# Building the experts' one-hot slot matrices on GpSimd, one token tile at a time

**Profile.** How to read it: one execution, slowest core, us unless ns; L and a number is a source line. 1 busy time by engine, 2 the same in 40 slices (tenths; PEclk the granted TensorE clock), 3 DMA queues, 4 the chain that set the end, 5 groups by cost and what they waited for, 6 DMA issues and landing times.

```text
span 744.1 us, 13333 instructions
## 1 busy us (share of the span) xinstructions
PE 630.1 (85%) x4880; PEld 562.8 (76%) x4880; DVE 488.1 (66%) x1258; ACT 372.9 (50%) x857; POOL 281.8 (38%) x293
## 2 busy tenths in 40 slices
PE   1429989799899746749899999798999999999994
PEld 1428866569898532438788888698999999999993
DVE  3357969675612887575777775388478677786762
ACT  0016887783532548365666543442256556565541
POOL 2535334353400515013332433201244666666533
PEclk9857999999999956669999999889999999999998
DMA  7910000206000290300000002103066767788843
GB/s 209 213 47 4 2 2 1 96 1 192 1 1 1 74 217 1 116 1 5 3 5 3 4 7 85 48 1 118 18 257 182 254 186 245 229 195 259 185 112 68
DMA packets 30412, 67.89 MB, mean 91 GB/s; under 512 B 6890, under 2 KB 20755, under 8 KB 28011
## 3 DMA queue, kind: packets, MB, share of 16 engines
q0 software_dynamic: 13200, 48.20, 22.6%
q1 hardware_dynamic: 17147, 18.84, 9.5%
HBM read 60.90 MB, written 6.61 MB: 91 GB/s over the span
## 4 chain that ended last, share of the span: by engine, by line
PE 47%; DVE 6%; ACT 2%; issue 2%; POOL 1%; POOLq 0%; DVEq 0%; ACTq 0%
PE bank L1861 10%; PE bank L1821 4%; PE bank L1824 4%; PE bank L1825 4%; PE bank L1823 4%; PE bank L1822 4%; PE bank L1741 3%; PE bank L1677 2%; PE bank L1720 2%; DVE amx L2434 1%; PE bank L1697 1%; PE bank L1727 1%; PE bank L1639 1%; PE bank L1703 1%; DVE big L2440 1%
## 5 line engine op out<-in xcount | busy, mean ns | idle before, releaser
L2509 DVE TENSOR_SCALAR big<-bank 128x256 f32<-128x256 f32 (+1 forms) x126 | 52.1, 414 | 55.0 <-PE bank L1825 54.8
L1274 ACT ACTIVATE big<-bank 128x256 f32<-128x256 f32 (+1 forms) x126 | 47.6, 379 | 50.6 <-PE bank L1825 50.6
L798 POOL TENSOR_TENSOR big<-big,arc 128x423 f32<-128x423 f32 (+1 forms) x48 | 37.8, 816 | 77.4 <-DVE arc L2454 77.4
L825 POOL DMA_INDIRECT total<-big,goal x32 | 53.6, 1674 | 24.4 <-issue 17.7
L1821 PE MATMUL bank<-x_lead,w_lead 128*128 128x256 f32 x192 | 56.4, 294 | 0.1
L1824 PE MATMUL bank<-x_both,w_lead 128*128 128x256 f32 x192 | 54.4, 283 | 0.0
L1825 PE MATMUL bank<-x_both,w_rest 128*128 128x256 f32 x192 | 54.1, 282 | 0.0
L1823 PE MATMUL bank<-x_lead,w_rest 128*128 128x256 f32 x192 | 54.0, 281 | 0.0
L1822 PE MATMUL bank<-x_rest,w_lead 128*128 128x256 f32 x192 | 54.0, 281 | 0.0
L2520 DVE SCALAR_TENSOR_TENSOR big<-big 128x256 f32<-128x256 f32 (+1 forms) x126 | 50.3, 410 | 0.0
L832 POOL DMA_INDIRECT big<-x_rows,origin x32 | 33.4, 1045 | 41.0 <-DVE goal L2566 23.2
(11 more groups left out here) (530 smaller groups left out, 1988.8 us busy)
## 6 DMA issues: line engine op xcount, KB each, us to landing
big<-in_patches SPq DMA_DIRECT2D x1, 1536.0 KB, 8.1
areg<-in_e_gate_up SPq DMA_DIRECT2D x1, 1536.0 KB, 6.5
shared_lead<-in_e_gate_up POOLq DMA_DIRECT2D x1, 1536.0 KB, 6.9
wreg<-in_ffn_w SPq DMA_DIRECT2D x1, 1152.0 KB
ffw_lead<-in_ffn_w POOLq DMA_DIRECT2D x1, 1152.0 KB, 7.1
out<-total SPq DMA_DIRECT2D x2, 423.0 KB
wreg<-in_in_w SPq DMA_DIRECT2D x2, 419.0 KB, 8.5
wreg<-in_in_w SPq DMA_DIRECT2D x4, 209.5 KB, 9.5
```

Of the source, the lines that this page charges most:

```text
L825: pool.indirect_dma_start(out=total, in_=YS[:, j % 2, q * D:(q + 1) * D], in_offset=None, out_offset=bass.IndirectOffsetOnAxis(ap=goal[:, ...
L1274: nc.scalar.activation(GS[:, n % 3, 0:w], bank[2 * (n % 2)][:, 0:w], ACT.Silu).then_inc(S["g_silu"], 1)
L2509: v.tensor_scalar(UM[:, n % 3, 0:w], bank[2 * (n % 2) + 1][:, 0:w], 10.0, -10.0, ALU.min, ALU.max).then_inc(S["u_clip"], 1)
```

**Timings so far.**

| what | value |
|---|---|
| median of three executions | 746.13 us |
| the profiled execution's own time | 745.91 us |
| its span | 744.1 us |
| TensorE matmul busy | 630.1 us (85%) |
| VectorE busy | 488.1 us (66%) |
| ScalarE busy | 372.9 us (50%) |
| GpSimd busy | 281.8 us (38%) |
| TensorE's share of the chain that ended last | 47% |

**Computes.**

```python
scores = jnp.sqrt(jax.nn.softplus(flat @ gate_w))            # 1128 tokens x 8 experts
_, indices = jax.lax.top_k(scores + gate_bias, 2)
weights = jnp.take_along_axis(scores, indices, axis=1)
weights = weights / jnp.clip(weights.sum(axis=-1, keepdims=True), 1e-06)
y = _expert(flat, w1s, w2s, w3s)                             # the shared expert
# _expert: silu(min(x @ W1, 10)) * clip(x @ W3, -10, 10) @ W2, hidden width 768
out = y + (each token's two experts, times their weights)
```

**Change tried.** VectorE no longer compares and multiplies whole matrices in item 2. It computes `row_of` and `col_of` as before and signals; GpSimd, behind its first two weight loads, then makes the matrices with three instructions for each of the 18 tiles, whose per-token numbers are column scalars. TensorE waits before each placing product for its own tile's three instructions, where it waited once for everything. The values are the same.

```diff
@@ GpSimd
             load_weights(0, GATE_UP, "e_gate_up", ld_w)
             load_weights(0, DOWN, "e_down", ld_down)
+            pool.wait_ge(S["picked"], 2)
+            pool.wait_ge(S["iota_ready"], 3)
+            for k in range(2 * TT):
+                t = k % TT
+                pool.tensor_scalar(SLOT_COL[:, k, :], column[:, :], col_of[:, k:k + 1], None, ALU.is_equal).then_inc(S["spread"], 1)
+                pool.tensor_scalar(SLOT_ROW[:, k, 0:CHUNKS], column[:, 0:CHUNKS], row_of[:, k:k + 1], token[:, t:t + 1], ALU.is_equal, ALU.mult).then_inc(S["spread"], 1)
+                pool.tensor_scalar(SLOT_ROW[:, k, CHUNKS:2 * CHUNKS], column[:, 0:CHUNKS], row_of[:, k:k + 1], weight[:, k:k + 1],
+                                   ALU.is_equal, ALU.mult).then_inc(S["spread"], 1)
@@ TensorE
                     if n == PLACED * KH + 2:
-                        pe.wait_ge(S["spread"], 3)
                         o = bank[6][:, 0:2 * CHUNKS]
                         for k in range(2 * TT):
                             r = rows(k % TT)
+                            pe.wait_ge(S["spread"], 3 * (k + 1))
                             last = mm(o, SLOT_COL[0:r, k, :], SLOT_ROW[0:r, k, :], start=k == 0, stop=k == 2 * TT - 1)
@@ VectorE, spread_step(m), called after block m of item 2
-                    st.add(v.scalar_tensor_tensor(out=col_of[:, :], in0=row_of[:, :], scalar=-float(P), in1=slotf[:, :],
-                                                  op0=ALU.mult, op1=ALU.add))
-                    st.wait()
-                elif m < 3:
-                    part = slice((m - 1) * TT, m * TT)
-                    v.tensor_tensor(SLOT_COL[:, part, :], column[:, :].unsqueeze(1).to_broadcast([P, TT, P]),
-                                    col_of[:, part].unsqueeze(2).to_broadcast([P, TT, P]), ALU.is_equal).then_inc(S["spread"], 1)
-                elif m == 3:
-                    st.add(v.tensor_tensor(SLOT_ROW[:, :, CHUNKS:2 * CHUNKS], column[:, 0:CHUNKS].unsqueeze(1).to_broadcast([P, 2 * TT, CHUNKS]),
-                                           row_of[:, :].unsqueeze(2).to_broadcast([P, 2 * TT, CHUNKS]), ALU.is_equal))
-                    st.wait()
-                elif m == 4:
-                    dve.wait_ge(S["iota_ready"], 3)
-                    for k in range(2):
-                        part = slice(k * TT, (k + 1) * TT)
-                        st.add(v.tensor_tensor(SLOT_ROW[:, part, 0:CHUNKS], SLOT_ROW[:, part, CHUNKS:2 * CHUNKS],
-                                               token[:, :].unsqueeze(2).to_broadcast([P, TT, CHUNKS]), ALU.mult))
-                    st.wait()
-                else:
-                    v.tensor_tensor(SLOT_ROW[:, :, CHUNKS:2 * CHUNKS], SLOT_ROW[:, :, CHUNKS:2 * CHUNKS],
-                                    weight[:, :].unsqueeze(2).to_broadcast([P, 2 * TT, CHUNKS]), ALU.mult).then_inc(S["spread"], 1)
+                    v.scalar_tensor_tensor(out=col_of[:, :], in0=row_of[:, :], scalar=-float(P), in1=slotf[:, :],
+                                           op0=ALU.mult, op1=ALU.add).then_inc(S["picked"], 1)
```

**Estimate beforehand.** TensorE was taken to set the pace: about 0.8 us won in item 2, but GpSimd's late end starts the block after the placing later, in sum 0.5 to 3.1 us later; forecast 748.0 us, range 745.0 to 755.0.

**Effect.** Change in run time: +1.8%.

The changed kernel takes 760.11 us (median of eight executions, 757.27 to 761.78) where the kernel before, measured beside it, takes 746.25 us (744.71 to 748.55): a ratio of 1.0184, 95% interval 1.0163 to 1.0205, or 13.9 us more. (A ratio here is estimated from all the executions and can differ a little from the quotient of two medians.) The profiled execution has a span of 757.4 us, 13.3 us above the one before.

A forecast was written before the change was run, and what follows sets the result against it.

The forecast's parts named there:

- 17.6 to 20.2 us: GpSimd's 18 rounds in all, at 0.98 to 1.12 us a round, ending at 528.6 to 531.2 us.
- some 0.1 us of start in each: Start cost assumed in each GpSimd instruction, giving 0.42 us for the comparison and 0.28 to 0.35 for each of the others.
- The forecast's fixed part: Start cost of GpSimd's three instructions in each of 18 rounds, some 0.1 us each: 5.4 us.
- Its part for columns: GpSimd's time for columns beyond the start: 0.32 us for 128 columns, 0.18 to 0.25 us for 32.
- The fear behind the long upper range: In GpSimd's rounds, a comparison could cost more than a multiplication, so the range reached up to 755.0 us.
- The forecast's price for one column scalar: GpSimd's time for 192 columns with one column scalar, 572 ns, used to estimate the rounds.
- GpSimd's lateness: GpSimd ends late, so the block after the placing starts at 528.8 to 531.4 us instead of 528.3.
- 0.8 to 1.1: Item 2: removing VectorE's whole-matrix comparisons gives TensorE back about 0.8 us, 1.1 us with the ragged ends.
- only the last product behind it: In the placing, TensorE follows GpSimd tile by tile, so only the last product, 0.2 us, stands behind GpSimd's end.
- gathers and weight loads: They are moved by as much as TensorE and bring no wait of their own.

**Why the prediction was wrong.**

The direction was right (slower), the size was not: 748.0 us with a range to 755.0 was forecast, 760.1 us was measured.

**The main cause: GpSimd's 54 short instructions take 28.6 us, and TensorE, which sets the pace there, waits for them.** The forecast gave GpSimd 17.6 to 20.2 us. The failed step is "some 0.1 us of start in each" of its instructions, taken from a 132 ns memory set, which has no input. Put by themselves into GpSimd's idle time in the kernel before, on 32 and on 128 columns, one tensor-scalar instruction takes 0.34 and 0.59 us with one operation, 0.48 and 0.78 us with two: some 0.26 and 0.38 us of each belong to the instruction and not to its columns. For 18 rounds of one and two of them that is 18 x (0.26 + 2 x 0.38) = 18.4 us fixed, and by the same rows 18 x (128 x 2.6 + 64 x 3.1) ns = 9.6 us for columns, 28.0 in all. The agreement with 28.6 is in part luck: from 524 us on, with VectorE idle, a round took 1.48 us and not the 1.55 of this sum, so 26.6 us are the rounds themselves, and the other 2.0 us come from the earlier rounds, which ran beside VectorE's work. The forecast's fixed part was 18 x 0.3 = 5.4 us, too small by a factor of about three and a half. Its part for columns was right for the comparison (0.32 us for 128 columns, measured 0.33) and too large for the two short ones (0.18 to 0.25 us for 32 columns, measured 0.10), which hid a part of the miss. The fear behind the long upper range, that comparing costs GpSimd more than multiplying, did not come true: three comparisons on 32 columns took 1.02 us, three multiplications 1.03.

The Trainium skill, "GPSIMD Engine Reference", section 2.1, says that on this engine an instruction is broadcast and then looked up and called in software on its cores, at the cost of one call, tens of cycles. The traces agree that there is a cost per instruction, 0.26 and 0.38 us in the forms measured; they do not show what it consists of.

The forecast's price for one column scalar, 572 ns for 192 columns, was a mean of unlike instructions. In the kernel before:

```profile
154.04 0.43 POOL L727 TENSOR_SCALAR wreg<-wreg,normw 128x192 f32<-128x192 f32 x1
154.46 0.42 POOL L727 TENSOR_SCALAR wreg<-wreg,normw 128x192 f32<-128x192 f32 x1
154.85 1.32 POOL L727 TENSOR_SCALAR wreg<-wreg,normw 128x192 f32<-128x192 f32 x1
```

Five of the six took some 0.42 us, and the third 1.32, beside an instruction of VectorE with two inputs (154.83 to 155.88 us). They multiply by a column scalar and by the constant 1.0. At 0.42 us for 192 columns they are cheaper than the prices above, by which two operations would take 0.98. So those prices hold for the forms that were measured; why this one is cheaper stays open.

That the number of instructions is the cause is shown from two sides. With GpSimd making the same matrices in nine whole-matrix instructions over twice the columns (6912 for 3456) it was done in 16.6 us, and the kernel took 745.91 us, a ratio of 1.0024 (0.9990 to 1.0057) to the kernel before. With 18 of the 54 instructions left to it and the rest put back on VectorE it was done in 12.6 us, and the kernel took 745.20 us, a ratio of 0.9998 (0.9972 to 1.0024).

**A term was missing: TensorE's clock.** The forecast let only GpSimd's lateness pass to the end. While TensorE mostly waited, its granted clock fell from 1.00 to 0.50 (1.2 of 2.4 GHz), and the first 20 of the 30 products in the three blocks behind the placing ran at that level: the three blocks took 5.67 us where they take 3.65. With eight products that nobody reads ahead of each of the last ten waits, the clock stayed at 1.00 and the blocks took 3.65 us; that kernel took 757.42 us. So the clock is 2.0 us of the loss in these blocks, and 0.2 us more in the last placing product, which took 0.45 us to the next product in place of 0.25: 2.2 us, the difference of the two spans (757.4 and 755.2). The Trainium skill, "TensorE: Matmul & The Clock Gate", part 1, says that the array's clock is gated to half when TensorE idles and released by sustained work; both traces agree with that.

**The sum as it is.** Counted from GpSimd's first weight load, the block behind the placing starts at 32.2 us (539.52 - 507.31) where it started at 20.3 (528.25 - 507.91): 11.9 us, the clock's 0.2 in the last placing product among them. The clock adds 2.0 in the blocks behind. The changed trace was already 0.6 us ahead at that weight load, ahead of everything the change touches, which is no gain of it. 11.9 + 2.0 - 0.6 = 13.3 us, the difference of the spans.

**What held.** Freeing VectorE gave TensorE something in item 2: from GpSimd's first weight load to the first placing product it is 15.15 us instead of 16.41, so 1.26 us were won where 0.8 to 1.1 were forecast. TensorE followed GpSimd tile by tile with only the last product behind it, as forecast, though it took 0.45 us and not 0.2; with a single wait for all 54 instructions the kernel took 766.13 us, 6 us more. And gathers and weight loads brought no loss of their own: the first product behind item 3's `up` starts 13.31 us later (545.19 against 531.88) and the span is 13.3 us longer.

**What to carry to other kernels.**

Price work for GpSimd by instructions first and by columns second: here a tensor-scalar instruction cost 0.34 to 0.48 us for 32 columns, and 54 short ones took longer than nine over twice the columns (28.6 and 16.6 us). Take such a price from rows of the same form, not from a memory set, and look at single instructions before you trust a mean. An engine idle for 23 us in the profile is room for a job only if the whole job fits ahead of its reader; if TensorE has to wait for it, add the blocks that it then runs at the lower clock.

**What the runs showed of the hardware that was not expected.**

In these traces GpSimd and VectorE stretch each other when VectorE reads two operands from the on-chip buffer. In the changed kernel GpSimd's 128-column comparison took 0.59 or 0.60 us, but 1.12 us at 515.58 us, beside VectorE's product and subtraction with two such inputs; with VectorE idle, from 524 us on, all rounds took 1.48 us, against 28.6 / 18 = 1.59 us on average, so about 2.0 us of the 28.6 go with it. When GpSimd's own instruction had two inputs it was worse, and VectorE paid, as the timeline of VectorE in the whole-matrix kernel shows:

```profile
507.94 0.42 DVE L2531 TENSOR_SCALAR big<-bank 128x256 f32<-128x256 f32 x1 [0.24 <-PE bank L1847]
508.28 1.90 DVE L2542 SCALAR_TENSOR_TENSOR big<-big 128x256 f32<-128x256 f32 x1
510.10 0.41 DVE L2531 TENSOR_SCALAR big<-bank 128x256 f32<-128x256 f32 x1
510.43 2.00 DVE L2542 SCALAR_TENSOR_TENSOR big<-big 128x256 f32<-128x256 f32 x1
```

The product of 0.42 us took 1.90 and 2.00 us, while the clip between, which reads from a bank, kept its 0.41. GpSimd's two subtractions ran from 507.78 to 509.90 and from 509.85 to 512.15, and each product ended 0.28 us behind the end of one of them (510.18 and 512.43). GpSimd's multiplication of 1.32 us at 154.85, too, ended 0.29 us behind VectorE's instruction beside it. So these rows look like one instruction waiting for the other to end, and not like two at half speed; no run tests that. TensorE lost 1.24 us there, in two waits (0.41 and 0.83 us) for ScalarE; ahead of the longer one ScalarE had itself waited 1.87 us for VectorE's product. The Trainium skill, "GPSIMD Engine Reference", section 1, says that the engine shares its interfaces to the buffer with VectorE and that instructions of VectorE with two inputs there contend; these rows agree.
